# ScalarE writes the key mask of layer 0's second attention pass into PSUM

## The edit

ScalarE copies the mask into each score bank (`seed`) behind the exponential that last read it, and for the next batch's first two units behind the last exponential of a batch. The score products then accumulate onto what stands in the bank (`start` false) and the identity product is dropped. In the prologue TensorE writes each of the four banks once by a product, before the first copies. GpSimd makes the next batch's `mask_k` earlier in its list. Layer 1 is as before.

```diff
@@ GpSimd, iteration
+                if layer == 0 and more:
+                    mask_for_k(b.plus(1))
                 if more:
                     copy_ctx(b.plus(1), at + 1)
                 if prep:
                     q_rest(b.plus(2))
                 add_bias(b, at, layer)
-                if layer == 0 and more:
-                    mask_for_k(b.plus(1))
@@ ScalarE
-                ins.then_inc(s["exp_done"], 1)
+                    ins.then_inc(s[("exp_first", "exp_done")[half]], 1)
+
+            def seed(b, u):
+                if u == 0:
+                    act.wait_ge(s["mask_k_ready"], b.n + 1)
+                for half in range(2):
+                    if b.n * UNITS + u >= 2:
+                        act.wait_ge(*((s["exp_done"], b.n * UNITS + u - 1 + ST_CREDIT) if half else (s["exp_first"], b.n * UNITS + u - 1)))
+                    act.activation(ps[2 * (u % 2) + half][:, :].rearrange("p (h s) -> p h s", h=2),
+                                   mask_k[:, b.p, u % QC:u % QC + 1, :].broadcast_to([P, 2, S]), ACT.Copy).then_inc(s["st_seeded"], 1)
+
+            def exp_and_seed(b, u, layer, more):
+                exp(b, u, layer)
+                if layer == 0 and u + 2 < UNITS:
+                    seed(b, u + 2)
+                elif layer == 0 and more and u == UNITS - 1:
+                    for k in range(2):
+                        seed(b.plus(1), k)
@@ ScalarE, prologue
+                if layer == 0:
+                    act.wait_ge(s["st_bits"], 4)
+                    for u in range(2):
+                        seed(Batch(0, 0), u)
@@ ScalarE, iteration: every exp(b, u, layer) becomes exp_and_seed(b, u, layer, more)
@@ TensorE, scores
-                        if layer == 0:
-                            pe.wait_ge(s["mask_k_ready"], b.n + 1)
-                    pe.wait_ge(s["exp_done"], b.n * UNITS + u - 1 + ST_CREDIT)
+                    if layer == 1:
+                        pe.wait_ge(s["exp_done"], b.n * UNITS + u - 1 + ST_CREDIT)
+                if layer == 0:
+                    pe.wait_ge(s["st_seeded"], (b.n * UNITS + u) * 2 + half + 1)
...
-                                    qk[0:ROWS, b.p, 0, h, :], start=(j == 0), stop=(layer == 1), skip_group_check=True)
-                if layer == 0:
-                    ins = pe.matmul(bank[:, :].rearrange("p (h s) -> p h s", h=2), ident16[:, :],
-                                    mask_k[:, b.p, c:c + 1, :].broadcast_to([P, 2, S]), start=False, stop=True, skip_group_check=True)
+                                    qk[0:ROWS, b.p, 0, h, :], start=(layer == 1 and j == 0), stop=True, skip_group_check=True)
@@ TensorE, prologue
+                    for n in range(4):
+                        pe.matmul(ps[n][:, :].rearrange("p (a n) -> p a n", a=4), ident16[:, :],
+                                  ident16[:, :].rearrange("p (o n) -> p o n", o=1).broadcast_to([P, 4, P]),
+                                  start=True, stop=True, skip_group_check=True).then_inc(s["st_bits"], 1)
```

More of the change, by code:

```diff
@@ L255, in build @@
             max_psum mx_done m_chain mT_psum mT_ready m_written
-            st_ready exp_done pv_done o_read o_chain o_ready oproj resid
+            st_bits st_seeded st_ready exp_first exp_done pv_done o_read o_chain o_ready oproj resid
             root_vec rt_stats r1_vec r1_gate r1_exp r1_sum r1_token factored passed base_out
@@ L873, in iteration @@
                 listing = at > 0
-                exp(b, 0, layer)
-                exp(b, 1, layer)
+                exp_and_seed(b, 0, layer, more)
+                exp_and_seed(b, 1, layer, more)
                 if prep:
@@ L880, in iteration @@
                     list_centre(layer * B + at - 1)
-                exp(b, 2, layer)
+                exp_and_seed(b, 2, layer, more)
                 if prep:
@@ L885, in iteration @@
                     q_high(b2)
-                exp(b, 3, layer)
-                exp(b, 4, layer)
+                exp_and_seed(b, 3, layer, more)
+                exp_and_seed(b, 4, layer, more)
                 if prep:
@@ L892, in iteration @@
                         write_max(b.plus(1))
-                    exp(b, u, layer)
+                    exp_and_seed(b, u, layer, more)
                     if listing and u == 5:
```

## The program it belongs to

```python
energy = jnp.einsum('nqhd,nkhd->nhqk', q, k)
energy = jnp.where(mask == 0, jnp.float32(-1e+20), energy)
attn = jax.nn.softmax(energy / jnp.sqrt(jnp.float32(E)), axis=3)
out = jnp.einsum('nhqk,nkhd->nqhd', attn, v).reshape(B, Q, E)
```

## The kernel as it stood

| what | value |
|---|---|
| median of 3 runs | 915.72 us (907.2 to 923.16) |
| profiled execution, its own time | 906.81 us |
| its span in the trace | 905.1 us |
| PE busy | 734.3 us (81%) |
| DVE busy | 559.6 us (62%) |
| ACT busy | 342.7 us (38%) |
| POOL busy | 379.2 us (42%) |
| key-mask products (PE, L1055) | 128, first at 71.7 us, last at 309.4 us |
| exponentials (ACT, L823), both layers | 256, 595 ns each, 240.5 us idle before them |

### One profiled run, no edit

How to read it: one execution, slowest core, us unless ns; L and a number is a source line. 1 busy time by engine, 2 the same in 40 slices (tenths; PEclk the granted TensorE clock), 3 DMA queues, 4 the chain that set the end, 5 groups by cost and what they waited for, 6 DMA issues and landing times. The chain is left out here.

```text
span 905.1 us, 14367 instructions
## 1 busy us (share of the span) xinstructions
PE 734.3 (81%) x4644; PEld 486.4 (54%) x4644; DVE 559.6 (62%) x1450; ACT 342.7 (38%) x708; POOL 379.2 (42%) x649
## 2 busy tenths in 40 slices
PE   1668899989998897999925777878887955999995
PEld 1434555555554454666612444544454434999995
DVE  1255777778776436353457568888888763646552
ACT  0303345345443432222111236335544452556552
POOL 7731553765663324000066155666654151232232
PEclk9587999999999889999966789999998886999998
DMA  8492745855879322222226342254244133664640
GB/s 267 109 242 43 208 129 180 263 169 162 251 204 365 112 76 82 83 87 89 65 75 160 70 128 75 78 137 119 73 111 127 31 110 108 184 176 126 181 110 7
DMA packets 107979, 121.55 MB, mean 134 GB/s; under 512 B 13660, under 2 KB 94428, under 8 KB 107858
## 3 DMA queue, kind: packets, MB, share of 16 engines
q1 hardware_dynamic: 97810, 106.19, 39.6%
q0 software_dynamic: 6784, 12.33, 5.5%
q10 hardware_dynamic: 3312, 2.11, 0.9%
HBM read 71.87 MB, written 49.45 MB: 134 GB/s over the span
## 5 line engine op out<-in xcount | busy, mean ns | idle before, releaser
L823 ACT ACTIVATE prob<-ps 128x512 f32<-128x512 f32 x256 | 138.5, 595 | 240.5 <-PE ps L1055 142.3
L1350 DVE TENSOR_REDUCE mx<-ps 128x2 f32<-128x512 f32 x256 | 167.1, 686 | 64.2 <-PE ps L1028 41.2
L1025 PE MATMUL ps<-qk 97*128 97x256 bf16 x512 | 107.7, 297 | 29.9 <-DVE mx L1350 20.2
L1052 PE MATMUL ps<-qk 100*128 100x256 bf16 x512 | 96.8, 284 | 14.2 <-DMA qk<-m_parts 9.2
L1069 PE MATMUL ps<-prob,v 128*32 128x256 f32 x1024 | 88.1, 423 | 20.8 <-DVE oT L1378 12.2
L1025 PEld LDWEIGHTS ps<-qk 97*128 97x128 bf16 x512 | 40.2, 102 | 98.3 <-DVE mx L1350 68.3
L1219 PE MATMUL ps<-w_place,prob 128*128 x156 | 76.8, 616 | 1.7 <-ACT prob L907 1.7
L758 POOL DMA_INDIRECT out<-eo,y_slot x24 | 36.4, 1518 | 98.2 <-ACT eo L957 89.2
L616 POOL DMA_INDIRECT xn_all<-y_tiles,y_slot x32 | 31.0, 968 | 104.6 <-DMA y_tiles<-prob 96.1
L1052 PEld LDWEIGHTS ps<-qk 100*128 100x128 bf16 x512 | 49.4, 103 | 45.0 <-issue 16.3
L1307 PE MATMUL ps<-w,hT_high 128*128 128x256 f32 (+1 forms) x384 | 70.3, 283 | 0.0
(11 more groups left out here) (205 smaller groups left out, 1411.5 us busy)
## 6 DMA issues: line engine op xcount, KB each, us to landing
x_lists<-gate SPq DMA_DIRECT2D x16, 1024.0 KB, 9.3
w_raw<-in_w SPq DMA_DIRECT2D x16, 1024.0 KB, 7.0
k_parts<-ks SPq DMA_DIRECT2D x16, 384.0 KB, 2.7
q_parts<-qs SPq DMA_DIRECT2D x16, 384.0 KB, 2.7
qk<-q_parts SPq DMA_DIRECT2D x32, 192.0 KB
qk<-k_parts SPq DMA_DIRECT2D x32, 192.0 KB
prob<-x_lists SPq DMA_DIRECT2D x39, 128.0 KB, 2.0
y_tiles<-prob SPq DMA_DIRECT2D x39, 128.0 KB, 1.7
```

What stands on the lines that cost most here:

```text
L823: ins = act.activation(prob[:, u % 4, 2 * half:2 * half + 2, :], ps[2 * (u % 2) + half][:, :].rearrange("p (h s) -> p h s", h=2), ACT.Exp, ...
L1025: ins = pe.matmul(bank[:, j * S:(j + 1) * S], qk[0:ROW_MASK + 1, b.p, 0, h, c * P:(c + 1) * P], qk[0:ROW_MASK + 1, b.p, 1, h, :], start=(j ...
L1052: ins = pe.matmul(bank[:, j * S:(j + 1) * S], qk[0:ROWS, b.p, 1, h, c * P:(c + 1) * P], qk[0:ROWS, b.p, 0, h, :], start=(j == 0), stop=(la ...
L1350: dve.tensor_reduce(mx[:, c, 2 * pair:2 * pair + 2], mps[k % 2][:, :].rearrange("p (h s) -> p h s", h=2), AX_X, ALU.max).then_inc(s["mx_do ...
```

## Expected

TensorE was taken to set the pace in layer 0's attention. Keeping 1.6 us per batch, 11 us over seven, less 2.5 us in the last, gave about 9 us off 915.72: 907 us, 8 times in 10 between 896 and 917.

## On the chip

Change in run time: -1.1%.

The changed kernel takes 904.15 us (median of 20 runs, 896.59 to 911.47) against 915.89 us of the kernel before (20 runs): 11.7 us less, ratio 0.9889 with a 95% interval of 0.9864 to 0.9915. A ratio counts only executions within 1.5% of the fastest of their kernel and a median counts all, so the two differ where many are slower. The traced execution took 904.35 us, with a span of 902.6 us.

The account below looks back on a forecast made before the run.

Parts of the forecast that it names:

- The sum: Whole kernel: 1.6 us saved per batch, 11 us over seven, less 2.5 us in the last batch, about 9 us.
- Products shorter by 3.5 us per batch: Layer 0 attention: TensorE issues 3.5 us less per batch; of 1.76 us in the first four units 0.9 is kept.
- 0.7 us kept in the last four units: Last four units of a batch: exponentials and copies ahead of the router's evacuation leave about 0.7 of 1.76 us.
- The tail: Last unit's exponentials to the next batch's first: the forecast sum gave it no term of its own.
- The last batch, 2.5 us lost: Last batch, without maxima: four ScalarE operations make some four units 2.18 us instead of 1.55, 2.5 us lost.
- The feared hold-up: Rival: copies delay maxima load and K, Q evacuations by 1.09 us or more per batch; 935 us; over 2% slower, chance 0.05.

## Afterwards

### Why the prediction was right, and where it was not

907 us was forecast, with 896 to 917 as its range, and 904.15 us was measured, 1.1% less than before. The sum was right in size, but partly by luck: a gain that it left out and a loss that it left out cancel.

**The cause of the gain.** The change takes 128 identity products (identity times mask, one per score bank of the second pass) out of TensorE's list, and it lets GpSimd make the mask earlier. Both parts count. With the products deleted alone, nothing put in their place, the kernel took 907.8 us against 915.25 us; with GpSimd's new order alone it took 908.72 us. Where the gain sits is shown by the part of a middle batch from the first exponentials of unit 0 to those of unit 4 (a batch has eight units): it took 15.83 us before, 14.94 us with the products deleted, and 14.11 us with the change, while the changed kernel with GpSimd's old order again takes 14.94 us. The whole of the seven first batches shows the gain only where both parts are there: 217.62 and 212.29 us in two traces of the change, against 222.64 and 221.40 us before, 220.45 us with the products deleted alone, 222.12 us with the order alone and 222.88 us with the change in the old order. ScalarE's copies, 8.9 us per batch (71.6 us over eight), show no cost in these seven: the same kernel without them took 217.34 us.

**Products shorter by 3.5 us per batch, of which little is kept.** This was the central step and it held. Of the 3.5 us, 1.76 us fall into the first four units, and it was said that VectorE's reductions for the row maxima allow half of it there, 0.9 us. With the products deleted alone this part went from 15.83 to 14.94 us, 0.89 us, and TensorE's longest wait for a reduction there rose from 0.82 to 1.18 us. That it is exactly the half was a guess that came true. In the changed kernel the part went to 14.11 us. The other 0.83 us come from GpSimd's order, which the prediction left out of the sum: VectorE's scaling of the attention output, ahead of the last reductions, takes 0.29 us in place of 1.13, because GpSimd's product of two tiles no longer stands beside it, and the wait fell to 0.34 us.

**0.7 us kept in the last four units.** From unit 4 to unit 7 the middle batches went from 7.14 to 6.73 us, 0.41 us. The reason given was that ScalarE's copies and exponentials hold TensorE up. It does wait for them (0.81 us ahead of the products with the values of unit 5, 0.66 us for ScalarE's evacuation for the router), but they are not what limits the gain: with the products deleted and no copies at all, this part takes 6.70 us, and TensorE waits 1.52 us there for VectorE's small steps that split the row maxima into bf16 parts.

**The tail, which the prediction took to be unchanged.** This is the step that failed. From the exponentials of a batch's last unit to the first of the next batch it took 9.22 us in the mean before and 10.37 us after, in a second pair of traces 9.19 and 9.75. Two things stand in it that were not there before. TensorE's clock, 0.99 over the middle of the stage before, is 0.91 after, with some 3 us near the lower of its two levels at the end of most batches, so that the products with the value weights take 2.3 to 3.8 us in place of 1.99. And VectorE's small steps for the router's list now run beside GpSimd's work on large tiles: one took 1.01 us in place of 0.16, and TensorE waited 1.39 us behind it. Neither needs the copies. The clock falls with the products deleted alone too (0.50 from 190 to 195 us), and TensorE waits 0.97 and 1.26 us for the list in single batches of the kernels with the products deleted alone and with GpSimd's order alone, the second with every product in place and a clock of 0.97. Short products put into TensorE's waits brought the changed kernel's clock to 0.97, but its tails still took 10.05 us in the mean, with waits for the list of up to 2.23 us; only a tail without such a wait got shorter (the sixth, 7.51 us against 9.04 and 8.38). That kernel took 901.2 us, ratio 0.9887 to the kernel before, where the change has 0.9889: a cost of the clock in the time of the whole kernel is not shown, as most of what it gives back becomes a wait for VectorE.

The rows of the last three units before a tail go together with the clock behind them. TensorE's waits there add up to 0.84 us of 7.14 before, with the clock over the middle of the stage at 0.99, to 1.47 us of 6.73 in the changed kernel, at 0.91, to 1.52 us of 6.70 with the products deleted alone, at 0.93, and to 0.15 us of 6.74 with the waits filled, at 0.97. The Trainium skill, page "TensorE: Matmul & The Clock Gate", section "What's actually happening", says that the clock follows how busy TensorE has recently been, with 1.2 and 2.4 GHz as its levels; these traces agree, with 0.99 over the stage before and 0.91 after.

**The last batch, 2.5 us lost.** The size held. The last batch has no maxima beside it, and there ScalarE's copies do cost: from unit 0 to unit 7 it went from 12.91 to 15.51 us, and from 12.36 to 15.04 us in the second pair, with ScalarE busy nearly without a pause. The shape was other than said: a unit was to take 2.18 us in place of 1.55 in some four units, and took 2.0 us, with the rest of the loss in the other steps. With the products deleted alone and no copies this batch took 12.00 us.

**The sum.** 1.6 us per batch were forecast, 11 us over seven. The traces show 5.0 us (222.64 to 217.62) and 9.1 us (221.40 to 212.29). At the first activation of the experts' stage of layer 0 the changed kernel is ahead by 3.8 and 6.2 us, 5.0 us in the mean. The four traced executions took 906.81 and 909.74 us before, 904.35 and 899.64 us after, a mean difference of 6.3 us, most of it in this stage. The medians over all runs differ by 11.7 us. Both traces of the kernel before are of executions faster than its median, and where the other 5 us lie is not shown. The code behind this stage, which no edit touched, took 581.4 to 591.5 us in the ten traces, so a few executions cannot place 5 us.

**The feared hold-up did not come.** The rival outcome was that the copies might delay the load of the maxima and ScalarE's evacuations of K and Q by a pair of operations in every batch, up to 935 us. No loss from it shows: first halves of the batches are 1.7 us shorter.

### What to carry to other kernels

Work moved from the busiest engine to an idle one is worth the removed issue time only where no other engine is close behind: here deleting 28 us of products brought 7.5 us by the medians, because VectorE's reductions limited one half of each batch and the tail gave back some of the rest. Count a batch by segments, from one event to the same event later, in both traces: segments without waits for the router's list repeated to 0.02 us here and show effects of 0.4 us that 20 timed runs cannot. Look at the order of every engine that the change touches, also of one that seems idle: GpSimd's order was worth 0.83 of the 1.72 us gained in the first half of a batch here. When TensorE gets less to do but not less to wait for, look at its granted clock right behind the waits; filling the waits tells whether the clock costs time, and here another engine's wait stood right behind it.

### What was not expected of the hardware

- VectorE's smallest steps were stretched up to tenfold beside GpSimd: `wts`, two elements per partition, took 1.71 us in one trace and 0.16 us in others, and a step of 128x8 took 0.16 or 1.01 us. Which step is hit depends on when GpSimd gets its input, so a change on ScalarE moved the long steps from the split of the maxima (1.06 us in the mean before, 0.19 us after) to the router's list.
- It matters what GpSimd does beside: the same scaling of 128x128 elements took 1.13 us beside its product of two tiles and 0.29 us beside its mask step, which reads one.
- The clock of TensorE fell to its lower level in the changed kernel behind units in which it waited 0.81 and 0.66 us; with these waits filled by short products, and everything else as long as before, it did not fall there.
- ScalarE's copy from SBUF (bf16) to PSUM takes 612 ns in the mean, and its exponential from PSUM to SBUF 599 ns: the copy into PSUM was no faster.
